# Layer 0's two opening rounds as direct quarter products instead of seven-product rounds

## The diff under test

The first group's two layer-0 rounds are no longer seven products of sums but four quarters of the result, each the sum of two plain quadrant products (24 matmuls each, so 96 in a round where there were 84). Each quarter stays in one PSUM bank and is rounded from there: the sums of the state, the evacuations and the sums of banks are gone from these two rounds. A21 is now transposed as it is as well (K_Y12, in the place that T4 takes later), and T1 to T4 (K_S1, K_S2, K_S3, K_B1) are summed, transposed and rounded beside and after the direct products. The raw weights lie in the fp16 buffers of rh (`rh_hi`, `rh_lo`) and not in `nx_hi`, and their transposition moves behind the last transposed quadrant.

```diff
+    DIRECT = ((0, K_A0, K_A1), (2, K_A0, K_A1), (3, K_Y12, K_S4), (1, K_Y12, K_S4))
...
-        w_room = nx_hi[:, :, :, :].rearrange("p k b d -> p (k b d)").bitcast(F32)
-        w_raw = w_room[:, 0:6 * D].rearrange("p (k d) -> p k d", d=D)
-        w_in = w_room[:, 6 * D:12 * D].rearrange("p (k d) -> p k d", d=D)
...
+        w_raw, w_in = (half[:, :, :].rearrange("p q n -> p (q n)").bitcast(F32)[:, 0:6 * D].rearrange(
+            "p (k d) -> p k d", d=D) for half in (rh_hi, rh_lo))
...
+            def direct_product(g, q):
+
+                o = direct_bank(g, q)
+                if g == 0 and DIRECT_RANK[q] == 3:
+                    pe.wait_ge(m_lo_done, 1)
+                elif g == 1:
+                    pe.wait_ge(m_lo_done, DIRECT_RANK[q] + 2)
+                batch = q // 2
+                for half, k in enumerate(DIRECT[DIRECT_RANK[q]][1:]):
+                    pe.wait_ge(t_hi_done, HB * (T_RANK[k] + 1))
+                    pe.wait_ge(t_lo_done, HB * (T_RANK[k] + 1))
+                    pe.wait_ge(n_hi_done[0], 4 * g + 2 * batch + 2)
+                    pe.wait_ge(n_lo_done[0], 4 * g + 2 * batch + 2)
+                    for j in range(HB):
+                        for n, (a, b) in enumerate(((ny_hi, t_hi), (ny_hi, t_lo), (ny_lo, t_hi))):
+                            last = nc.tensor.matmul(o[:, :], a[:, 4 * g + q - q % 2 + half, j, :],
+                                                    b[:, T_PLACE[k], j, :], start=(half == 0 and j == 0 and n == 0),
+                                                    stop=(half == 1 and j == HB - 1 and n == 2))
+                last.then_inc(prod_done, KS - 3 if DIRECT_RANK[q] == 3 else 1)
...
 # TensorE, layer(0, 0)
                     transpose_rows(K_A1, range(1, HB))
+                    direct_product(0, 0)
+                    transpose_rows(K_Y12)
+                    pe.wait_ge(top_ready, 1)
+                    direct_product(0, 2)
                     transpose_rows(K_S4)
-                    transposed(K_A0)
-                    pe.wait_ge(top_ready, 1)
-                    layer_product(0, 0, K_A0)
+                    direct_product(0, 3)
                     transpose_rows(K_S1)
-                    transposed(K_A1)
-                    layer_product(0, 0, K_A1)
-                    transpose_rows(K_S2)
...
+                    direct_product(0, 1)
+                    transpose_rows(K_S2, range(2))
 # TensorE, layer(0, 1)
-                    layer_product(0, 1, K_A0)
-                    pe.wait_ge(w_hi_done, 2)
-                    pe.wait_ge(w_lo_done, 2)
+                    direct_product(1, 0)
+                    pe.wait_ge(w_hi_done, 1)
+                    pe.wait_ge(w_lo_done, 1)
+                    pe.wait_ge(t_hi_done, HB * (T_RANK[K_S1] + 1) + 2)
+                    pe.wait_ge(t_lo_done, HB * (T_RANK[K_S1] + 1) + 2)
                     for q in QUARTERS:
                         layer_out(0, 0, q)
-                    rest_of_layer(0, 1)
+                    direct_product(1, 2)
+                    direct_product(1, 3)
+                    pe.wait_ge(x1_ready, 4)
+                    transpose_rows(K_S2, range(2, HB))
+                    transpose_rows(K_S3)
+                    direct_product(1, 1)
+                    transpose_rows(K_B1)
+                    transpose_weights()
 # TensorE, step(0, 0, 0): between K_A0 and layer_out(0, 1, q)
+                    if p == 0 and t == 0:
+                        pe.wait_ge(w_hi_done, 2)
+                        pe.wait_ge(w_lo_done, 2)
...
 # VectorE, layer(0, 1)
-                    bias_x(0, 0)
-                    layer_sum(0, 0)
-                    sum_m(g, 0, LAYER_ORDER)
-                    sum_m(g, 3, LAYER_ORDER)
...
+                    rest_rows(K_S2, range(2))
+                    rest_m(g, 0)
+                    layer_sum(0, 0)
+                    rest_m(g, 2)
+                    sum_rows(K_S3)
+                    rest_m(g, 3)
+                    sum_rows(K_B1)
+                    rest_rows(K_S2, range(2, HB))
+                    rest_rows(K_S3)
+                    rest_m(g, 1)
+                    rest_n(0, 1, 0, 0)
+                    rest_n(0, 1, 0, 1)
+                    rest_rows(K_B1)
+                    sum_n(0, 1, 0)
+                    sum_biases()
+                    rest_turned_weights()
```

More of the change, by code:

```diff
@@ L35, in gnn_kernel @@
     LAYER_ORDER = (K_A0, K_S1, K_S2, K_S3, K_A1, K_B1, K_S4)
-    START_ORDER = (K_A0, K_A1, K_S1, K_S2, K_S3, K_B1, K_S4)
+    K_Y12 = KS
+    DIRECT = ((0, K_A0, K_A1), (2, K_A0, K_A1), (3, K_Y12, K_S4), (1, K_Y12, K_S4))
+    DIRECT_RANK = {0: 0, 2: 1, 3: 2, 1: 3}
     PLACE = {K_A0: 0, K_A1: 1, K_B1: 3, K_S2: 4, K_S4: 5, K_S3: 6, K_S1: 7}
@@ L161, in gnn_kernel, with direct_bank @@
         OPENS = (K_A0, K_S1, K_A1)
+        def direct_bank(g, q):
+            return (ps_a, ps_b, ps_c)[(DIRECT_RANK[q] + g) % 3]
         w0_in = sem("w0_in")
@@ L245, in gnn_kernel @@
         A21, A22 = rows(adj_in, HB, 0), rows(adj_in, HB, HB)
-        T_ROWS = {K_A0: A11, K_A1: A12, K_S4: A22, K_S1: A11, K_S2: t2_rows, K_S3: A21, K_B1: A12}
-        T_ORDER = (K_A0, K_A1, K_S4, K_S1, K_S2, K_S3, K_B1)
+        T_ROWS = {K_A0: A11, K_A1: A12, K_Y12: A21, K_S4: A22, K_S1: A11, K_S2: t2_rows, K_S3: A21, K_B1: A12}
+        T_ORDER = (K_A0, K_A1, K_Y12, K_S4, K_S1, K_S2, K_S3, K_B1)
+        T_PLACE = {k: k for k in range(KS)}
+        T_PLACE[K_Y12] = K_B1
         T_RANK = {k: n for n, k in enumerate(T_ORDER)}
@@ L295, in made, with made_direct @@
             return KS * g + order.index(k) + 1
+        def made_direct(g, q):
+            return KS * (g + 1) if DIRECT_RANK[q] == 3 else KS * g + DIRECT_RANK[q] + 1
         def step_of(s):
@@ L353, in n_place_free @@
             ks = ((K_A0, K_A1), (K_B1,), (K_S1, K_S2), (K_S3, K_S4))[part]
-            if layer == 0 and slot == 1 and p == 0:
-                e.wait_ge(prod_done, max(made(0, k, START_ORDER) for k in ks))
-            elif layer == 0 and slot == 1:
+            if layer == 0 and slot == 1 and p > 0:
                 e.wait_ge(prod_done, max(made(g_layer(p, 0), k, LAYER_ORDER) for k in ks))
@@ L363, in n_place_free @@
                 e.wait_ge(prod_done, max(made(g_step(p - 1, END, 1), k) for k in ks))
[L364 to L367, removed]
+            elif layer == 1 and slot == 1:
                 e.wait_ge(prod_done, max(made(g_step(p, 0, 0), k) for k in ks))
@@ L381, in load_x @@
                 if n == 3:
-                    sp.wait_ge(t_lo_done, KS * HB)
+                    sp.wait_ge(t_lo_done, (KS + 1) * HB)
                 if n >= 4:
@@ L541, in transpose_rows @@
                     else:
-                        pe.wait_ge(adj_in_done[j + (HB if k == K_S4 else 0)], 16)
+                        pe.wait_ge(adj_in_done[j + (HB if k in (K_Y12, K_S4) else 0)], 16)
                     if unit >= len(ps_adj):
@@ L552, in transpose_weights @@
                 pe.wait_ge(w_scaled, 1)
+                pe.wait_ge(t_lo_done, (KS + 1) * HB)
                 for k in range(1, 6):
@@ L568, in bank_free @@
             def bank_free(g, k):
-                if k == K_A0 and g > 0:
+                if k == K_A0 and g == 2:
+                    pe.wait_ge(m_lo_done, 4 * g)
+                elif k == K_A0 and g > 0:
                     pe.wait_ge(m_lo_done, 4 * (g - 1) + 1 + POS[2])
@@ L605, in step_product @@
                 bank_free(g_step(p, t, slot), k)
+                if p == 0 and t == 0 and slot == 0:
+                    pe.wait_ge(t_hi_done, HB * (T_RANK[k] + 1))
+                    pe.wait_ge(t_lo_done, HB * (T_RANK[k] + 1))
                 if t == 0:
@@ L646, in layer_out @@
                 g, n = g_layer(p, slot), n_layer(p, slot)
-                pe.wait_ge(m_hi_done, 4 * g + POS[q] + 1)
-                pe.wait_ge(m_lo_done, 4 * g + POS[q] + 1)
+                pe.wait_ge(m_hi_done, 4 * g + (4 if p == 0 else POS[q] + 1))
+                pe.wait_ge(m_lo_done, 4 * g + (4 if p == 0 else POS[q] + 1))
                 for k in range(HB):
@@ L655, in layer_out @@
                 last.then_inc(l0_done, 1)
-            def transposed(k):
-                pe.wait_ge(t_hi_done, HB * (T_RANK[k] + 1))
-                pe.wait_ge(t_lo_done, HB * (T_RANK[k] + 1))
             def layer(p, slot):
@@ L665, in layer @@
                     pe.wait_ge(top_op, 4)
-                    nc.tensor.matmul(ps_a[:, 0:2 * P], ones[:, :], top_diag[:, :, :].rearrange("p k n -> p (k n)"),
+                    nc.tensor.matmul(ps_c[:, 0:2 * P], ones[:, :], top_diag[:, :, :].rearrange("p k n -> p (k n)"),
                                      start=True, stop=True).then_inc(top_spread, 1)
                     transpose_rows(K_A1, range(1, HB))
+                    direct_product(0, 0)
+                    transpose_rows(K_Y12)
@@ L678, in layer @@
[L678 to L688, removed]
-                elif p == 0:
-                    layer_product(0, 1, K_A0)
```

(106 more changed lines are left out.)

11 lines of the change are left out of this document (removed).

## The program it belongs to

```python
# x: (16, 1024, 128) fp32, adj: (1024, 1024) fp32
h = relu(layernorm(x))
x = x + (adj @ (h @ weight) + bias)             # layer 0
h = relu(layernorm(x))
def step(h):                                    # layer 1: five gated steps
    m  = adj @ h                                # m_in = m_out = m
    av = concat([m, m], -1)
    u3 = h @ u3_w.T + u3_b
    z  = sigmoid(av @ w3_w.T + w3_b + u3)
    r  = sigmoid(av @ w4_w.T + w4_b + u3)
    hv = tanh(av @ w5_w.T + w5_b + (r * h @ u5_w.T + u5_b))
    return (1 - z) * h + z * hv
x = x + step(step(step(step(step(h)))))
```

## Where the time went without the edit

| | us |
|---|---|
| median of 3 runs | 1575.23 |
| profiled execution | 1574.88 |
| its span | 1573.1 |
| TensorE busy | 1464.5 (93%) |
| VectorE busy | 1256.9 (80%) |
| ScalarE busy | 948.5 (60%) |
| GpSimd busy | 169.8 (11%) |

### Profiler output for the unedited kernel

One profiled execution on the slowest core, in us unless ns is written; L12 is line 12 of the kernel. 1 busy time (PEld: TensorE's weight loads), 2 busy tenths in 40 slices (PEclk: granted clock), 3 DMA queues, 4 the chain that ended last, 5 costly groups with the idle time before them and its releaser, 6 DMA issues.

```text
span 1573.1 us, 19899 instructions
## 1 busy us (share of the span) xinstructions
PE 1464.5 (93%) x6951; PEld 673.5 (43%) x6951; DVE 1256.9 (80%) x1697; ACT 948.5 (60%) x1470; POOL 169.8 (11%) x388
## 2 busy tenths in 40 slices
PE   4778999999998899999998999999999889999997
PEld 3433444444443344444443434444444334444443
DVE  8866888888857978988877878888885787887777
ACT  5536566766546665676564755676664656556653
POOL 1212004400210001500101000440021000000000
PEclk9889999999999999999999999999999999999998
DMA  4011334321213243333212234422221323333322
GB/s 177 1 27 27 78 61 94 58 54 41 48 31 78 57 91 101 57 69 62 38 24 67 57 75 87 94 57 54 41 48 31 77 54 64 78 57 64 67 49 80
DMA packets 316625, 97.42 MB, mean 62 GB/s; under 512 B 310256, under 2 KB 311152, under 8 KB 316528
## 3 DMA queue, kind: packets, MB, share of 16 engines
q1 hardware_dynamic: 314800, 95.49, 28.3%
q10 hardware_dynamic: 1728, 0.66, 0.2%
HBM read 13.24 MB, written 8.39 MB: 14 GB/s over the span
## 4 chain that ended last, share of the span: by engine, by line
PE 77%; DVE 12%; ACT 5%; issue 4%; POOL 1%; DMA 1%; ACTq 0%; SPq 0%; DVEq 0%; POOLq 0%
PE ps_a L562 29%; PE ps_c L562 13%; PE ps_b L562 7%; PE ps_u L618 6%; PE ps_u L622 6%; PE ps_u L620 6%; PE ps_v L620 4%; PE ps_v L622 4%; PE ps_v L618 4%; DVE nx_lo L1190 2%; ACT ysc L810 1%; DVE t_lo L1111 1%; ACT nx_hi L826 1%; DVE rh L1236 1%; DVE area L1238 1%
## 5 line engine op out<-in xcount | busy, mean ns | idle before, releaser
L562 PE MATMUL ps_a<-t_hi,nx_hi 128*128 128x512 f16 x640 | 248.8, 389 | 47.1 <-ACT rh L850 19.8
L562 PE MATMUL ps_a<-t_lo,nx_hi 128*128 128x512 f16 x640 | 248.6, 388 | 0.0
L562 PE MATMUL ps_a<-t_hi,nx_lo 128*128 128x512 f16 x640 | 248.1, 388 | 0.0
L850 ACT ACTIVATE rh<-ps_a 128x512 f32<-128x512 f32 x144 | 85.1, 591 | 197.7 <-PE ps_a L562 161.1
L863 ACT ACTIVATE rh<-ps_v,bias,w_inv 128x512 f32<-128x512 f32 x160 | 123.8, 776 | 93.0 <-PE ps_v L622 93.0
L1271 DVE TENSOR_TENSOR rh<-rh,area 128x512 f32<-128x512 f32 x160 | 108.9, 691 | 65.8 <-ACT rh L868 62.0
L859 ACT ACTIVATE m_hi<-rh 128x512 f16<-128x512 f32 x144 | 90.1, 627 | 112.2 <-DVE rh L1221 111.7
L1226 DVE SCALAR_TENSOR_TENSOR m_lo<-rh,m_hi 128x512 f16<-128x512 f32 x144 | 99.0, 691 | 56.7 <-ACT m_hi L859 51.3
L1232 DVE SCALAR_TENSOR_TENSOR rh<-rh,area 128x1024 f32<-128x1024 f32 x80 | 97.8, 1222 | 44.7 <-ACT rh L863 44.3
L876 ACT ACTIVATE area<-ps_u,bias,w_inv 128x512 f32<-128x512 f32 x160 | 122.4, 771 | 17.2 <-PE ps_u L622 16.9
L868 ACT ACTIVATE rh<-ps_u,bias,w_inv 128x512 f32<-128x512 f32 x160 | 120.0, 774 | 17.6 <-PE ps_u L622 16.0
(11 more groups left out here) (180 smaller groups left out, 3053.3 us busy)
## 6 DMA issues: line engine op xcount, KB each, us to landing
xr<-in_x_dram SPq DMA_DIRECT2D x6, 1024.0 KB, 5.1
out_dram<-xr SPq DMA_DIRECT2D x6, 1024.0 KB, 4.0
area<-in_adj_dram SPq DMA_DIRECT2D x8, 512.0 KB, 8.3
nx_hi<-s SPq DMA_TRANSPOSE x128, 2.4
nx_lo<-s SPq DMA_TRANSPOSE x128, 2.5
area<-in_x_dram SPq DMA_DIRECT2D x2, 1024.0 KB, 5.1
nx_hi<-h_hi SPq DMA_TRANSPOSE x96, 2.4
nx_lo<-h_lo SPq DMA_TRANSPOSE x96, 2.5
```

The source lines that it names most:

```text
L562: last = nc.tensor.matmul(o[:, :], a[:, PLACE[k], j, :], b[:, k, j, :], start=(opens and j == 0 and n == 0), stop=(j == HB - 1 and n == 2) ...
```

## Timing with the edit

The kernel needs nearly the same time, 0.40% less.

The changed kernel takes 1568.92 us (median of 6 runs, 1568.05 to 1570.56) beside 1575.24 us for the kernel before (6 runs, 1574.36 to 1577.5). The ratio is 0.9960, with a 95% interval of 0.9948 to 0.9973: 6.3 us faster. The forecast was 1564.7 us.

What follows compares the result with a forecast made beforehand. The prediction took VectorE and a chain of waits to bound the opening; the second residual sum, 10 to 11 us earlier with the rest following, cut the total by about 10.5 us to 1564.7 us, range 1556 to 1573 us.

Steps and rivals of the forecast that it cites:

- That VectorE and a chain of waits pace the opening, not TensorE: Opening, kernel before: between 40 and 60 us VectorE is busy 19.93 of 20 us, TensorE 15.60, so VectorE and waits set the pace.
- That the 24 more matmuls go mostly into idle time: TensorE in the opening: 24 added matmuls, 2.59 us for 12, about 5.2 us, mostly in time idle before the change.
- The first residual sum near 68 us, some 13 us earlier: Slot 0's residual sum, at 80.80 us before, starts near 68 us after four direct quarters of 5.2 us end near 60 us.
- That the first round gains by no longer waiting for T2 to T4: First round: sums, transposes and low halves of T2 to T4 go behind it, so its last product no longer waits for them.
- The second residual sum near 104 us, 10 to 11 us earlier: Slot 1's residual sum, at 114.36 us before, gains less than the first because moved transposes, low halves and turned weights precede it.
- That the moments keep their length: After the second residual sum: moments, normalisation and first steps were said to keep their length, so the total falls about 10.5 us.
- The way to the other side: Slower case: turned weights' late low half starts the second sum 4 us later than before, 1579 us; slower by over 0.2%: 0.09.
- That the rest of the kernel moves with the second sum: Everything after the two residual sums is unchanged and should move with them, the total falling by about 10.5 us.

## Review

### Why the prediction was right in direction and too high in size

The measured gain, 6.3 us (1575.24 to 1568.92 us), has this cause: slot 0's residual sum starts 15.3 us earlier (80.80 to 65.46 us), because VectorE has 16.6 us less to do ahead of it (50.78 to 34.21 us busy); and 10.8 us of that is given back before slot 1's residual sum, because the stretch between the two grows from 33.56 to 44.33 us. There a ScalarE call that waits stands ahead of calls that are ready, and GpSimd's moments are slowed. What remains is 4.6 us at slot 1's sum and 4.8 us once the opening is over, at 341 us. The profiled executions differ by 6.8 us; of the other 2.0 us, 1.7 come near 1290 us and belong to TensorE's clock, as told below.

**That VectorE and a chain of waits pace the opening, not TensorE: right for the kernel before.** With VectorE work of about the removed size put back as repeats (VectorE 12.4 us busier up to the first residual sum, where the change took 11.2 us of sums and state halves away), the first sum came 9.3 us later, at 74.77 us, and the kernel took 1579.65 us, 10.7 us more; with ScalarE's repeats as well it took 1585.98 us, and the first sum started at 80.60 us.

**That the 24 more matmuls go mostly into idle time: not shown.** In the changed kernel TensorE is busy 38.68 of 42.67 us up to the first sum, and 19.92 of 20 us between 40 and 60 us, where it had been busy 15.60. Part of them may lengthen that stretch; no run took them out alone.

**The first residual sum near 68 us, some 13 us earlier: nearly right, it was 65.46 us.** The prediction laid TensorE's products end to end and had the first round end near 60 us and slot 1's first quarter near 66 us; they ended at 55.2 and 61.3 us, and slot 0's weight product then waited 2.0 us for low halves of T2. The term that it mis-sized is the work removed. It counted four state sums and three bank sums, 4.8 us, up to the first sum. But slot 1's state is also made before it: its four sums go too, and the low halves of the state, for both slots together, go from 8 operations (8.5 us) to 4 (4.9 us). The timeline before has, up to the first sum, eight state sums (5.5 us), three bank sums (2.0 us) and 3.6 us more of state halves: 11.2 us.

**That the first round gains by no longer waiting for T2 to T4: right, and the gain would last.** With T2 and T3 formed before slot 0's weight product, the first sum started 8.2 us later, at 73.64 us, but the second at 109.38 us, as in the changed kernel (109.79), and the time was 1570.93 us (2.0 us more, with intervals that overlap). That looks as if work put off came back in full; but that form is also free of the two losses told next. The form with the late T2 and T3 and without these losses had its second sum at 101.03 us and took 1563.14 us, 8.4 and 7.8 us less. So the late T2 and T3 are worth 8 to 9 us at both sums, and in the changed kernel the two losses hide it at the second.

**The second residual sum near 104 us, 10 to 11 us earlier: this step failed; it was 109.79 us, 4.6 us earlier.** The prediction let the moved transposes, low halves and turned weights stand ahead of the second sum at their durations only, and took the moments and the normalisation to keep their length. It did not follow ScalarE's queue. There slot 0's normalisation stands ahead of the rounding of T2's last and T3's blocks, and it waits for GpSimd's moments until 82.48 us, while five transposed blocks lie in the five banks. They are rounded from 85.57 us on, TensorE stands still for 6.71 us and starts the last direct product at 88.05 us, at its lower clock, with everything for slot 1 behind it. With that one normalisation call moved behind the roundings and nothing else, the last product started at 80.65 us, the second sum at 103.21 us, and the kernel took 1564.22 us: about the sum and the time that were forecast. That this time meets the forecast is in part luck, since the first sum, at 64.61 us, lay 3.4 us ahead of its forecast and two slowed GpSimd operations (2.13 and 2.02 us) were still in it. The Trainium skill, "PSUM — Partial Sum Buffer", section "Engine vs sequencer instructions", states that ScalarE's queue is a strict FIFO; these rows agree.

**That the moments keep their length: wrong too.** From the start of slot 0's moments to its normalisation it took 11.1 us (71.35 to 82.48 us), in the kernel before 8.0 us (86.70 to 94.65 us). Two GpSimd operations of 0.2 us took 2.35 and 2.08 us beside VectorE's sums for T3 and T4, which the change had moved there. With those sums moved away, and ScalarE's order left as it was, the normalisation started at 77.87 us and the second sum at 104.87 us, 4.9 us earlier, though the time stayed at 1569.26 us. With both moves together the second sum was at 101.03 us and the time 1563.14 us, whose interval overlaps that of the normalisation call moved alone. So the two costs lie partly beside each other: 6.6 and 4.9 us alone, 8.8 us together at the second sum, and of the second cost 2.2 us are left once the first is gone.

**The way to the other side did not come about.** The turned weights' low half was made at 104.9 us, 2.6 us before VectorE began the bias sum ahead of slot 1's residual sum, and it did not make slot 1's sum later than before.

**That the rest of the kernel moves with the second sum: right here.** The 4.6 us there were 4.8 us at 341 us. In the forms with a larger lead at the second sum 2.3 to 2.9 us of it were gone at 341 us, most of it in one or two groups of matmuls at the lower clock.

What stays open: the runs do not split the 15.3 us at the first sum exactly into the order (8.2 us when T2 and T3 are put back, 9.3 us beside the form with both moves) and the work (9.3 us when VectorE's is put back, 15.1 us with ScalarE's); the two overlap, and T4 and the added A21 were not tried by themselves.

### What to carry to other kernels

When a change lets waiting work start earlier, follow each engine's queue through the stretch behind it: the first call whose input comes from a slow chain (moments on GpSimd) holds up every ready call behind it, and one that frees PSUM banks for TensorE belongs ahead. Count what is taken away for both slots up to the landmark. Work that is only put off can keep its gain where it falls into gaps, as T2's and T3's blocks did here; before calling it worthless, compare two forms that have the same losses elsewhere. Before trusting a difference of 2 to 3 us in a kernel of this length, look for slow groups of matmuls in the chain and take the lead at a landmark inside the trace instead.

### What the runs showed of the hardware

TensorE's clock adds or takes 1.7 to 3 us far away from the change. Up to 1267 us the changed kernel leads the profiled run of before by about 5 us, and at 1301 us by 6.8 us. A window of the kernel before, the group of matmuls in its chain that starts there, and the window of the changed kernel over the same work:

```profile
1280.00:1290.00 10.00, 6.29 (x24) 2.46 (x23) 9.97 (x12) 3.66 (x4) 0.00 (x0) 0.87 0.13 27
```

```profile
1286.21 4.21 PE ps_a L562 x12
```

```profile
1275.00:1285.00 10.00, 6.28 (x30) 2.70 (x29) 9.90 (x11) 4.77 (x6) 0.00 (x0) 1.00 0.13 26
```

TensorE has the same idle gap in both (6.3 us busy of 10), but only the kernel before came out of it at the lower clock (0.87 instead of 1.00) and took 4.21 us for its next 12 matmuls instead of 2.59. A group wholly at the lower of the two levels, 1.2 instead of 2.4 GHz, took 5.28 us. Which gap is followed by the lower clock changes with the kernel and its shift in time; the run with the two quadrant sums moved had seven such groups after 400 us and the changed kernel six, 3.0 us apart. In the profiled executions this accounts for a trace that was 2.4 us ahead at 341 us and ended 0.5 us behind.

A GpSimd operation of 0.2 us that reads a few columns takes over 2 us when VectorE adds two large SBUF tensors (2.28 us) at that moment: 2.35 and 2.08 us in the changed kernel, none over 0.27 us in the same moments once the sums stood elsewhere, while one scaling operation, beside which T3's sum now ran, took 2.27 us.
